# Turning expert activations with sixteen VectorE block transposes instead of a DMA and seven TensorE transposes

**Profiler page.** The page is one execution under the profiler, slowest core; times in us unless marked ns, Lnnn a source line. Parts: engine busy times, 40 slices in busy tenths (PEclk is TensorE's granted clock), DMA queues, the critical chain, the costliest instruction groups (busy, mean ns, idle before and its releaser), DMA issues. The chain is left out here.

```text
span 990.7 us, 18041 instructions
## 1 busy us (share of the span) xinstructions
PE 909.2 (92%) x5436; PEld 790.9 (80%) x5437; DVE 440.9 (45%) x779; ACT 325.0 (33%) x905; POOL 488.8 (49%) x347
## 2 busy tenths in 40 slices
PE   3699898598999999999999999999979899999777
PEld 2478676588989999999998999999967787777565
DVE  6834973621232222322222223222218854974893
ACT  4325661521222212222122222222225534561573
POOL 2504770290660840937509375540005774776675
PEclk9899999799999999999999999999989999999979
DMA  9203546454462662556625556342214115113311
GB/s 341 102 25 120 210 182 255 110 179 141 120 206 76 180 183 68 184 150 180 183 58 176 169 165 193 93 127 79 69 66 146 33 56 189 42 42 119 94 44 64
DMA packets 124191, 129.23 MB, mean 130 GB/s; under 512 B 87232, under 2 KB 92352, under 8 KB 124160
## 3 DMA queue, kind: packets, MB, share of 16 engines
q1 hardware_dynamic: 22128, 64.52, 18.9%
q10 hardware_dynamic: 94752, 40.45, 15.1%
q0 software_dynamic: 7280, 23.86, 7.3%
HBM read 81.03 MB, written 29.88 MB: 112 GB/s over the span
## 5 line engine op out<-in xcount | busy, mean ns | idle before, releaser
L86 PE MATMUL bank<-whi,xTh 128*128 x624 | 219.3, 351 | 14.8 <-DVE xTl L1330 14.8
L88 PE MATMUL bank<-whi,xTl 128*128 x624 | 216.0, 346 | 0.0
L87 PE MATMUL bank<-wlo,xTh 128*128 x624 | 215.3, 345 | 0.0
L1080 POOL CAST whi<-shared 128x1536 fp32r<-128x1536 f32 (+2 forms) x49 | 67.4, 1376 | 233.0 <-PE bank L1199 182.5
L1087 POOL TENSOR_TENSOR wlo<-shared,whi 128x1536 fp32r<-128x1536 f32 (+1 forms) x42 | 151.0, 3595 | 3.4
L1255 ACT ACTIVATE act<-bank 128x384 f32<-128x384 f32 x78 | 39.3, 504 | 286.7 <-PE bank L88 251.9
L86 PEld LDWEIGHTS bank<-whi,xTh 128*128 128x128 f32 x624 | 118.5, 190 | 18.0 <-issue 16.0
L87 PEld LDWEIGHTS bank<-wlo,xTh 128*128 128x128 f32 x624 | 118.7, 190 | 2.2
L88 PEld LDWEIGHTS bank<-whi,xTl 128*128 128x128 f32 x624 | 118.2, 189 | 0.7
L1324 DVE STREAM_TRANSPOSE bank<-xrow 128x512 f32<-128x512 f32 x39 | 28.3, 727 | 164.2 <-DMA xrow<-dispatched_rows 164.2
L86 PE MATMUL bank<-whi,aTh 128*128 x234 | 92.4, 395 | 2.8 <-DVE aTh L1340 2.8
(11 more groups left out here) (244 smaller groups left out, 1679.2 us busy)
## 6 DMA issues: line engine op xcount, KB each, us to landing
shared<-in_experts SPq DMA_DIRECT2D x28, 768.0 KB, 4.7
actr<-act ACTq DMA_DIRECT2D x39, 448.0 KB, 3.2
shared<-in_experts SPq DMA_DIRECT2D x14, 832.0 KB, 4.6
xrow<-dispatched_rows ACTq DMA_DIRECT2D x156, 64.0 KB, 2.6
expert_rows<-ysb ACTq DMA_DIRECT2D x39, 256.0 KB, 2.1
xb<-in_x SPq DMA_DIRECT2D x4, 1024.0 KB, 8.6
first_raw<-in_experts SPq DMA_DIRECT2D x4, 768.0 KB, 8.5
res<-in_x SPq DMA_DIRECT2D x12, 256.0 KB, 5.0
```

Source lines behind the costliest of these rows:

```text
L86: nc.tensor.matmul(out, hi, rhi, start=first, stop=False)
L87: nc.tensor.matmul(out, hi, rlo, start=False, stop=False)
L88: return nc.tensor.matmul(out, lo, rhi, start=False, stop=last)
L1080: return eng.activation(dst, src, ACT.Copy) if eng is nc.scalar else eng.tensor_copy(dst, src)
```

**Starting point.**

| | us |
|---|---|
| median of 3 runs | 983.7 (983.6 to 985.38) |
| profiled execution, its time / its span | 992.26 / 990.7 |
| TensorE busy, whole span | 909.2 (92%) |
| VectorE / ScalarE / GpSimd busy, whole span | 440.9 (45%) / 325.0 (33%) / 488.8 (49%) |
| from 256 to 736 us (480 us): TensorE / VectorE / ScalarE / GpSimd busy | 474.19 / 132.96 / 104.61 / 218.38 |
| granted TensorE clock there, share of full | 0.99 |
| one tile, from VectorE's products at 488.18 to those at 501.88 | 13.70 |
| TensorE's waits for `actr<-act`, 240 to 740 us | 2.6, 4 times |
| 39 moves `actr<-act`, 448 KB each, from issue to landing | 3.2 (median) |

**Task.**

```python
xt = xn.reshape(-1, 512)                      # 2048 tokens
top_vals, top_idx = jax.lax.top_k(softmax(xt @ gate_w.T), 2)   # 8 experts, 2 per token
h1 = jnp.einsum('th,efh->tef', xt, w1)        # 512 -> 800
h3 = jnp.einsum('th,efh->tef', xt, w3)
act = jax.nn.silu(h1) * h3
expert_out = jnp.einsum('tef,ehf->teh', act, w2)   # 800 -> 512
y = jnp.einsum('te,teh->th', w_full, expert_out)
```

**Modification.** The DMA from `act` to `actr`, `actr` itself and the seven TensorE transposes go. VectorE instead turns each tile with sixteen transposes of 32 partitions x 224 elements (7 chunks x 32), straight from `act` into two adjoining PSUM banks that one access pattern spans. A VectorE transpose turns 32 x 32 blocks in place, so the program addresses source and destination block by block. The chunk with the 32 repeated features is now the first, the features are reordered on the host to suit, and the high copy and the low part are one instruction each (the low part with its small one for the repeated features). VectorE's order in a tile becomes: low part of the previous activations, turn of the next x, products A, low part of x, products B, turn of this tile's activations. ScalarE makes the high part of the previous activations ahead of part A's silu. At the start, x of the second tile is turned one weight piece earlier.

```diff
-        banks = [ctx.enter_context(nc.psum_tensor(f"bank{i}", [P, 512], F32)) for i in range(8)]
+        banks = [ctx.enter_context(nc.psum_tensor(f"bank{i}", [P, 512], F32)) for i in range(6)]
+        t["two_banks"] = ctx.enter_context(nc.psum_tensor("banks6_7", [P, 1024], F32))
+        banks += [t["two_banks"][:, 0:512], t["two_banks"][:, 512:1024]]
...
-        act, actr = sb("act", [P, AC * P]), sb("actr", [P, AC * P], F32R)
-
+        act = sb("act", [P, AC * P])
+
+        aT = t["two_banks"][:, 0:AC * P].rearrange("p (c t) -> p c t", c=AC)
...
             def up(n, part, base, at):
                 f = (FA, FB)[part]
+                if not isinstance(n, int) or n:
+                    pe.wait_ge((actA, actB)[part], n)
...
-            def transpose_act(n):
-
-                pe.wait_ge(act_moved, n * 16)
-                for c in range(AC):
-                    bank, o = (tA, c * P) if c < 3 else (tB, (c - 3) * P)
-                    cols = slice(c * P, (c + 1) * P) if c < AC - 1 else slice(FF, FF + 3 * FLAST)
-                    last = nc.tensor.transpose(bank[0:cols.stop - cols.start, o:o + P].bitcast(F32R), actr[:, cols],
-                                               t["identr"][:])
-                last.then_inc(aT_done, 1)
...
                 up(n, 0, base, at)
-                if before:
-                    transpose_act(n)
                 up(n, 1, base, at)
                 if before:
                     down(n, *place(n - 1))
...
             def hi_aT(n):
-                a.wait_ge(aT_done, n)
-                s.activation(aTh[:, 0:3, :], tA[:, 0:3 * P].rearrange("p (c t) -> p c t", c=3), ACT.Copy)
-                s.activation(aTh[:, 3:AC, :], tB[:].rearrange("p (c t) -> p c t", c=4), ACT.Copy).then_inc(aT_hi, 1)
+                a.wait_ge(act_turned, n)
+                if not isinstance(n, int) or n > 1:
+                    a.wait_ge(y_done, n - 1)
+                s.activation(aTh[:], aT[:], ACT.Copy).then_inc(aT_hi, 1)
...
-            def move_act(n):
-                a.wait_ge(actA, n + 1)
-                a.wait_ge(actB, n + 1)
-                a.dma_start(actr[:].bitcast(F32), act[:]).then_inc(act_moved, 16)
...
             def tile(n, before=True, after=True, fetch=True):
-                gate_part(n, 0)
                 if before:
                     hi_aT(n)
+                gate_part(n, 0)
                 gate_part(n, 1)
                 if after:
                     hi_xT(n + 2)
                     if fetch:
                         load_rows(n + 2)
-                move_act(n)
                 if before:
                     store_y(n)
...
+            def turn_act(n):
+                d.wait_ge(actA, n + 1)
+                d.wait_ge(actB, n + 1)
+                if not isinstance(n, int) or n:
+                    d.wait_ge(aT_hi, n)
+                    d.wait_ge(aT_lo, n)
+                for i in range(4):
+                    for j in range(4):
+                        last = v.transpose(aT[32 * j:32 * (j + 1), :, 32 * i:32 * (i + 1)],
+                                           act[32 * i:32 * (i + 1), :].rearrange("p (c f) -> p c f", c=AC)
+                                           [:, :, 32 * j:32 * (j + 1)])
+                last.then_inc(act_turned, 1)
+
             def lo_aT(n):
                 d.wait_ge(aT_hi, n)
-                v.tensor_tensor(aTl[:, 0:3, :], tA[:, 0:3 * P].rearrange("p (c t) -> p c t", c=3),
-                                aTh[:, 0:3, :].bitcast(F32), ALU.subtract)
-                v.tensor_tensor(aTl[:, 3:6, :], tB[:, 0:3 * P].rearrange("p (c t) -> p c t", c=3),
-                                aTh[:, 3:6, :].bitcast(F32), ALU.subtract)
-                last = aTh[2 * FLAST:3 * FLAST, AC - 1, :]
-                v.tensor_tensor(last, tB[2 * FLAST:3 * FLAST, 3 * P:4 * P], last.bitcast(F32),
-                                ALU.subtract).then_inc(aT_lo, 1)
+                v.tensor_tensor(aTl[:], aT[:, 1:AC, :], aTh[:, 1:AC, :].bitcast(F32), ALU.subtract)
+                last = aTh[2 * FLAST:3 * FLAST, 0, :]
+                v.tensor_tensor(last, aT[2 * FLAST:3 * FLAST, 0, :], last.bitcast(F32), ALU.subtract).then_inc(aT_lo, 1)
...
             def tile(n, before=True, after=True):
+                if before:
+                    lo_aT(n)
                 if after:
                     turn_x(n + 2)
                 up_part(n, 0)
-                if before:
-                    lo_aT(n)
-                up_part(n, 1)
                 if after:
                     lo_xT(n + 2)
+                up_part(n, 1)
+                turn_act(n)
 
             for i in range(NPC):
+                if i == 1:
+                    turn_x(1)
                 if i == 2:
-                    turn_x(1)
                     lo_xT(1)
```

More of the change, by code:

```diff
@@ L1044, in experts_block @@
         xTh, xTl = sb("xTh", [P, DC, P], F32R), sb("xTl", [P, DC, P], F32R)
-        act, actr = sb("act", [P, AC * P]), sb("actr", [P, AC * P], F32R)
+        act = sb("act", [P, AC * P])
+        aT = t["two_banks"][:, 0:AC * P].rearrange("p (c t) -> p c t", c=AC)
         aTh, aTl = sb("aTh", [P, AC, P], F32R), sb("aTl", [P, AC - 1, P], F32R)
         ysb = sb("ysb", [P, DM])
-        hA1, hA3, hB1, hB3, tA, tB, tX, yP = banks
+        hA1, hA3, hB1, hB3, xT, yP = banks[0:6]
         pool_turns, sp_turns = sem("pool_turns"), sem("sp_turns")
@@ L1058, in experts_block @@
         siluA, siluB, actA, actB = sem("siluA"), sem("siluB"), sem("actA"), sem("actB")
-        act_moved = sem("act_moved")
-        aT_done, aT_hi, aT_lo = sem("aT_done"), sem("aT_hi"), sem("aT_lo")
+        act_turned, aT_hi, aT_lo = sem("act_turned"), sem("aT_hi"), sem("aT_lo")
         y_done, y_copied, y_stored = sem("y_done"), sem("y_copied"), t["y_stored"]
@@ L1197, in down @@
                     w = bass.ds(at + (PIECE_AT[4] + c * DM), DM)
-                    three_passes(nc, yP[:, :], aTh[:, c, :], aTl[:, c, :], whi[:, w], wlo[:, w], c == 0, False)
-                last = mm(yP[:, :], aTh[0:3 * FLAST, AC - 1, :], whi[0:3 * FLAST, bass.ds(at + PIECE_AT[NPC - 1], DM)],
+                    three_passes(nc, yP[:, :], aTh[:, c + 1, :], aTl[:, c, :], whi[:, w], wlo[:, w], c == 0, False)
+                last = mm(yP[:, :], aTh[0:3 * FLAST, 0, :], whi[0:3 * FLAST, bass.ds(at + PIECE_AT[NPC - 1], DM)],
                           start=False, stop=True)
@@ L1223, in _ @@
                 tile(n)
-            transpose_act(EXPERT_TILES)
             down(EXPERT_TILES, *place(EXPERT_TILES - 1))
@@ L1241, in hi_xT @@
                     a.wait_ge(hB_done, n - 1)
-                s.activation(xTh[:], tX[:].rearrange("p (c t) -> p c t", c=DC), ACT.Copy).then_inc(xT_hi, 1)
+                s.activation(xTh[:], xT[:].rearrange("p (c t) -> p c t", c=DC), ACT.Copy).then_inc(xT_hi, 1)
             def hi_aT(n):
-                a.wait_ge(aT_done, n)
-                s.activation(aTh[:, 0:3, :], tA[:, 0:3 * P].rearrange("p (c t) -> p c t", c=3), ACT.Copy)
-                s.activation(aTh[:, 3:AC, :], tB[:].rearrange("p (c t) -> p c t", c=4), ACT.Copy).then_inc(aT_hi, 1)
+                a.wait_ge(act_turned, n)
+                if not isinstance(n, int) or n > 1:
+                    a.wait_ge(y_done, n - 1)
+                s.activation(aTh[:], aT[:], ACT.Copy).then_inc(aT_hi, 1)
             def gate_part(n, part):
@@ L1252, in gate_part @@
                 if not isinstance(n, int) or n:
-                    a.wait_ge(act_moved, n * 16)
-                f0, f = (0, FA)[part], (FA, FB)[part]
+                    a.wait_ge(act_turned, n)
+                f0, f = (P + FB - FLAST, P - FLAST)[part], (FA, FB)[part]
                 s.activation(act[:, f0:f0 + f], (hA1, hB1)[part][:, 0:f], ACT.Silu).then_inc((siluA, siluB)[part], 1)
-            def move_act(n):
-                a.wait_ge(actA, n + 1)
-                a.wait_ge(actB, n + 1)
-                a.dma_start(actr[:].bitcast(F32), act[:]).then_inc(act_moved, 16)
             def store_y(n):
@@ L1308, in up_part @@
                 d.wait_ge((hA_done, hB_done)[part], n + 1)
-                f0, f = (0, FA)[part], (FA, FB)[part]
+                at, f0 = (P + FB - FLAST, P)[part], (0, FLAST)[part]
                 if part:
-                    f -= FLAST
                     more = [P, P // FLAST - 1, FLAST]
[L1313 to L1316, removed]
+                    v.tensor_tensor(act[:, 0:P - FLAST].rearrange("p (r c) -> p r c", c=FLAST),
+                                    act[:, P - FLAST:P].unsqueeze(1).to_broadcast(more),
+                                    hB3[:, 0:FLAST].unsqueeze(1).to_broadcast(more), ALU.mult)
+                v.tensor_tensor(act[:, at:at + FA], act[:, at:at + FA], (hA3, hB3)[part][:, f0:f0 + FA], ALU.mult)\
                     .then_inc((actA, actB)[part], 1)
@@ L1323, in turn_x @@
                     d.wait_ge(xT_lo, n - 1)
-                v.transpose(tX[:], xrow[:]).then_inc(x_turned, 1)
```

(25 more changed lines are left out.)

**Forecast.** TensorE was taken to set the pace, busy 474.19 of 480 us, with a tile of 13.70 us. The terms -20.7 - 4 + 1.8 - 0.7 = -23.6 us gave 960 us, 8 times in 10 between 955 and 974.

**After the run.** The edit saved 2.5% of the run time.

The kernel after takes 958.66 us (median of 4 runs, 957.04 to 961.68) against 983.75 us before: ratio 0.9745, 95% interval 0.9718 to 0.9771, 25.1 us less.

The account below looks back on a forecast made before the run.

Parts of the forecast that it names:

- TensorE's transposes: Seven a tile leave TensorE's path; they cost 0.53 us before the next matmul, times 39 tiles, 20.7 us gained.
- The waits for the moved activations: TensorE's waits go, about 4 us gained: 2.6 us between 240 and 740 us, the rest at the first tiles.
- The DMA itself was hidden.: The removed move of the activations was claimed to be hidden, apart from TensorE's waits of about 4 us.
- Sixteen transposes of VectorE: Added in each tile: 0.43 us each, started 0.35 to 0.43 us apart, 6.3 us together.
- Slack: VectorE's low part ends near 512.7, the next down projection is due at 514.3: 1.6 us to spare a tile.
- the slower case that the forecast named: VectorE transposes into PSUM take 0.60 us, not 0.39; the chain outlasts the slack by 1.8 us; slower had chance 0.10.
- The last tile: Nothing to hide behind: aTl, ready at 730.1 before, estimated at 731.9, so 1.8 us given back.
- The earlier turn of the second x tile at the start: At the start, turning the second input tile earlier gives perhaps 0.7 us.

**Why the prediction was right.**

The kernel became 25.1 us faster (958.7 us), where 23.6 us were forecast (960 us, with a range of 955 to 974). The main cause is that TensorE, which sets the pace, lost seven transposes a tile: with those alone put back the kernel took 980.6 us, 22 us more. The second cause is that TensorE no longer waits for a DMA that sometimes lands late: with the DMA and the wait for it put back on top, it took 991.5 us, 10.9 us more. In the kernel before these waits, with what else differs, were worth less, 6 to 7 us by the medians (below). What pays for it, 6.97 us of VectorE a tile, is hidden up to about 8 us, except at the last tile.

- **TensorE's transposes, forecast 20.7 us.** Right in kind, a little small. They push the next matmul back by 0.53 us, which was the term, but also stretch the first matmul behind them from 0.19 to 0.25 us. 22 us were measured for 38 tiles; those of the 39th stood in the stretch of the last tile, judged below.
- **The waits for the moved activations, forecast 4 us.** Too small, the largest miss. The forecast took 2.6 us for the middle of the block and 1.4 us for the first tiles; the trace of before has 1.53 and 2.66 us in two of these alone, 6.8 us of waits in all, and its eight stretched tiles exceed the usual 13.70 us by 10.2 us. A wait cost 0.25 us more than its record, and behind the longest the granted clock was 0.50 for two us, which cost some 1.1 us more. That execution was 8.5 us above the median, so a usual one pays less: the kernel with the seven transposes put back took 4.0 us less than the kernel before on the same chip and has a last tile 2.9 us dearer, which leaves 6 to 7 us for the waits and for a plain tile of 13.70 instead of 13.66 us. With DMA and wait put back into the kernel after they cost 10.9 us. They vary from run to run: without them a kernel with the same TensorE work lay within 978.8 to 981.7 us, with them within 983 to 996 us, and the kernel before within 978.2 to 991.8 us.
- **"The DMA itself was hidden."** Right: with the DMA put back and nothing on TensorE waiting for it, 958.7 us, no change, though it landed up to 6.7 us after its issue.
- **Sixteen transposes of VectorE, forecast 6.3 us.** 6.97 us measured. Each lasts 0.42 us, as estimated from the wider one (0.73 us for 512 elements). The step that failed was the overlap: VectorE's 96-element product was followed after 0.17 us though it lasts 0.25, and I took the same for transposes; they start 0.436 us apart, more than their length.
- **Slack, forecast 1.6 us a tile.** 1.14 us in the trace: the turn is 0.7 us longer than forecast, the steps before and behind it together 0.3 us shorter, and the next down projection comes 0.1 us sooner. It was tested: two more transposes a tile changed nothing (960.5 us, tile about 13.08), six more made the tile 14.49 us and the kernel 1,016 us. So the slower case that the forecast named (a transpose of 0.60 us makes the tile 14.9 us and the kernel 1,028 us) was a real one: six more make VectorE's transposes 9.4 us a tile, as much as sixteen of 0.59 us. I estimate the point at which the tile starts to grow at 0.50 us for each of sixteen (6.97 + 1.1 us).
- **The last tile, forecast 1.8 us lost.** 2.9 us: from the down projection before to the last one it was 8.26 us and is 11.13 us (688.99 to 700.12). The longer turn is 0.7 us of the 1.1 us missed.
- **The earlier turn of the second x tile at the start, forecast 0.7 us gained.** Not seen, and not settled. In the pair of traces the first matmul begins 0.55 us later: VectorE reached the turn before the rows had landed and stood 1.30 us for the DMA, and the weight piece that used to run ahead of the turn then stood between it and `xTl`. But the five test kernels, which start as the kernel after does, began at 178.52 to 180.86 us, four of them ahead of the 180.81 us of before, so one pair of traces can't give the sign.

The sum came nearer than its terms, and that is luck: the transposes and the waits were too small by 1.3 and 2 to 3 us, the last tile and the start too kind by 1.1 us and some part of a us. With 22 us for the transposes and 2.9 us lost at the last tile, the 25.1 us between the medians leave 6.0 us for the waits and all that was not measured by itself, in line with the 6 to 7 us above. The 10.9 us that the waits cost when DMA and wait were put back into the kernel after would overshoot it by nearly 5 us; why they cost more there is open.

The Trainium skill, "VectorE: DVE Perf Modes", section "The three transpose paths", says that VectorE turns 32 x 32 blocks only. The trace fits: sixteen instructions, each addressing one row of blocks and one column of blocks in each of the seven chunks, stand for seven transposes of TensorE. The same page, "Rules for kernel authors", advises TensorE for a 128 x 128 transpose whose destination may be PSUM; here the destination is PSUM, TensorE is the bottleneck, and VectorE was the better place (TensorE's seven cost 22 us, VectorE's sixteen 2.9 us at the last tile), so the measurement decides. For the time of the instructions alone the advice holds: 0.53 us on TensorE against 6.97 us on VectorE.

**What to carry to other kernels.**

Price an instruction by the engine that sets the pace: 0.6 us a tile taken from TensorE was worth 22 us, and 7 us a tile given to VectorE cost nothing in the loop, and would have cost something only where its chain, added up from hand-over to hand-over, outlasted the next use; measure that slack by adding dummy work until the tile grows. A DMA whose median landing is well hidden (3.2 us, asked for after 5.0) can still cost time if the bottleneck engine waits for it: look at the longest landing and at the spread of the tiles, not at the median. The last tile has nothing to hide behind, so a longer chain is paid there in full.

**What the runs showed of the hardware.**

- VectorE's transposes in a row did not overlap: 0.42 us long, 0.436 us from start to start for 32 x 224 float32 from SBUF into PSUM. The same into SBUF, six in a row, started 0.41 us apart and lasted 0.40 us (median). Two products of VectorE in a row did overlap: 0.25 us long and followed after 0.17 us.
- A move of 448 KB that lands in 3.2 us as a rule took 7.8 us beside two loads of 768 KB, with the DMA engines 90% busy.
- After standing still for 2.66 us TensorE ran for some two us with matmuls 0.35 us apart instead of 0.19 us, with the granted clock at 0.50, its level of 1.2 GHz; after standing for 1.53 us it was granted the full clock. Behind the wait ahead of the last tile's down projection, 2.8 us before the change and 6.6 us after it, the granted clock was 0.50 over four us in both kernels.
